# Two graph layers on one core: the sums of W and its transpose, made by VectorE in place of GpSimd

**Profile.** How to read it: one execution, slowest core, us unless ns; L and a number is a source line. 1 busy time by engine, 2 the same in 40 slices (tenths; PEclk the granted TensorE clock), 3 DMA queues, 4 the chain that set the end, 5 groups by cost and what they waited for, 6 DMA issues and landing times.

```text
span 1145.7 us, 13926 instructions
## 1 busy us (share of the span) xinstructions
PE 904.7 (79%) x4432; PEld 442.1 (39%) x4432; DVE 737.8 (64%) x1666; ACT 797.9 (70%) x1330; POOL 640.5 (56%) x397
## 2 busy tenths in 40 slices
PE   7798589884997859984998848979599867988556
PEld 3344534351443524442443614435144433445111
DVE  3732596639857397558866398663985568762663
ACT  5344369963899349973799438994499736995796
POOL 5974875557645586557755675465764567512001
PEclk9899689987998779977899679997799777997887
DMA  6866868775878767785687757886577856643563
GB/s 232 282 207 247 299 229 287 297 302 188 305 279 321 277 219 265 262 336 214 250 318 288 283 184 287 295 318 256 216 268 265 317 237 239 235 168 126 203 227 122
DMA packets 49786, 290.72 MB, mean 254 GB/s; under 512 B 5536, under 2 KB 7584, under 8 KB 23072
## 3 DMA queue, kind: packets, MB, share of 16 engines
q1 hardware_dynamic: 49712, 289.83, 68.5%
HBM read 285.61 MB, written 4.19 MB: 253 GB/s over the span
## 4 chain that ended last, share of the span: by engine, by line
PE 34%; ACT 23%; DVE 16%; issue 12%; POOL 9%; DMA 5%; ACTq 0%; DVEq 0%; SPq 0%; POOLq 0%
PE acc L916 12%; ACT left L646 7%; PE acc L822 7%; ACT adjt L709 7%; ACT adjt L717 6%; DVE k_rows L436 6%; POOL k_rows L332 5%; PE work L886 4%; DMA adjt<-adj_t 4%; DVE adjt L520 3%; PE work L896 3%; PE work L800 3%; POOL deg_inv L341 2%; PE work L874 2%; DVE adjt L522 1%
## 5 line engine op out<-in xcount | busy, mean ns | idle before, releaser
L332 POOL TENSOR_TENSOR k_rows<-pair 128x1024 f32<-128x1024 f32 (+1 forms) x192 | 372.1, 1945 | 86.6 <-DMA pair<-adj_pairs 66.2
L916 PE MATMUL acc<-adjt,weighed 128*64 128x512 f32 x1024 | 285.7, 683 | 64.7 <-ACT weighed L727 63.3
L709 ACT ACTIVATE adjt<-adjt,edge 128x2048 f32<-128x2048 f32 x128 | 256.2, 2002 | 20.1 <-DVE low_b L522 13.6
L341 POOL TENSOR_TENSOR deg_inv<-deg,minus_half 128x1 f32<-128x1 f32 x128 | 151.6, 1184 | 206.1 <-DVE deg L450 205.3
L436 DVE CUSTOM_DVE_ANT_0 k_rows<-k_rows,gate 128x1024 f32<-128x1024 f32 (+1 forms) x192 | 233.6, 1253 | 44.4 <-POOL k_rows L332 44.4
L717 ACT ACTIVATE adjt<-adjt,shift 128x2048 f32<-128x2048 f32 x128 | 256.1, 2001 | 0.1
L520 DVE CUSTOM_DVE_ANT_0 adjt<-adjt,src_row 128x1024 f32<-128x1024 f32 x128 | 190.8, 1491 | 90.0 <-ACT exps L699 61.6
L822 PE MATMUL acc<-k_rows,scaled 128*64 128x512 f32 (+3 forms) x640 | 190.0, 604 | 59.1 <-ACT scaled L656 59.1
L800 PE MATMUL work<-cst,k_rows 128*128 128x128 f32 x960 | 150.3, 290 | 45.4 <-DVE deg_part L436 25.8
L646 ACT ACTIVATE left<-work 128x512 f32<-128x512 f32 (+3 forms) x288 | 149.0, 527 | 48.9 <-PE work L800 32.1
L800 PEld LDWEIGHTS work<-cst,k_rows 128*128 128x128 f32 x960 | 106.0, 145 | 184.1 <-issue 121.8
(11 more groups left out here) (70 smaller groups left out, 801.0 us busy)
## 6 DMA issues: line engine op xcount, KB each, us to landing
adjt<-adj_t SPq DMA_DIRECT2D x128, 1024.0 KB, 5.7
pair<-adj_pairs SPq DMA_DIRECT2D x80, 1024.0 KB, 6.2
pair<-adj_pairs SPq DMA_DIRECT2D x16, 896.0 KB, 5.1
pair<-adj_pairs SPq DMA_DIRECT2D x16, 768.0 KB, 5.9
pair<-adj_pairs SPq DMA_DIRECT2D x16, 640.0 KB, 4.1
pair<-adj_pairs SPq DMA_DIRECT2D x16, 512.0 KB, 4.0
pair<-adj_pairs SPq DMA_DIRECT2D x16, 384.0 KB, 5.2
x_norm<-x_rows SPq DMA_DIRECT2D x8, 512.0 KB, 10.9
```

The costliest lines, as they stand in the source:

```text
L332: nc.gpsimd.tensor_tensor(k_rows[:, at:at + w], p[:, 0:w], p[:, w:2 * w], ALU.add).then_inc(s_sum, 1)
L341: nc.gpsimd.tensor_tensor(deg_inv[:, r:r + 1], deg[:, r:r + 1], minus_half[:, r:r + 1], ALU.pow).then_inc(s_deg, 1)
L709: nc.scalar.activation(a, a, ACT.Prelu, bias=edge[:, j:j + 1], scale=-1.0, alpha=STEEP).then_inc(s_steep, 1)
L916: m = pe.matmul(chunk_of(acc1, q), weighed[j % 2][:, :], adjt[j % ADJT_SLOTS][:, q * CHUNK:(q + 1) * CHUNK], start=(j == 0), stop=False)
```

**Timings so far.**

- median of 3 runs: 1147.43 us (1145.96 to 1150.88)
- the profiled execution, time and span: 1147.48 us, 1145.7 us
- PE busy: 904.7 us (79%)
- ACT busy: 797.9 us (70%)
- DVE busy: 737.8 us (64%)
- POOL busy: 640.5 us (56%), of it the sums (L332, x192) 372.1 us
- DMA: 290.72 MB, mean 254 GB/s
- mean granted TensorE clock: 0.868

**Computes.**

```python
# layer 0
Ws = 0.5 * (W + swapaxes(W, -1, -2))          # W = adj
K = Ws * sigmoid(U @ U.T)
d = rsqrt(maximum(K.sum(axis=-1), 1e-12))
y = w_scale * einsum('bnm,bmc->bnc', K * d[:, :, None] * d[:, None, :], h)
# layer 1
e = f_src[:, :, None] + f_dst[:, None, :]
dj = 0.8 * adj + 0.2 * e
att = softmax(where(dj > 0, dj, -1e12), axis=1)
y = relu(einsum('bij,bjo->bio', att, h))
# h is relu(layernorm(x)) ahead of each layer; x = x + y behind each
```

**Modification.** GpSimd's `sum_unit` is gone. VectorE's `k_unit` and `make_k` become `make_row`, which first adds the one or two units of a row and then applies their gates, with the waits that GpSimd had. Rows 0 to 5 of the batch after next are made whole in tiles 10 to 15 of a step (`MAKE_AHEAD_AT`), rows 6 and 7 of the next batch in tiles 1 and 2 (`MAKE_AT`), and rows 8 to 15 where they were. SyncE's loads follow the new order of the sums.

```diff
-K_IN = {r: [r] if r >= UNIT else [r + 1] if r + 1 < UNIT else [] for r in range(TILES)}
-SUM_IN = {r: UNITS_OF[r + 1] for r in range(UNIT - 1, TILES - 1)} | {2: [11, 12], 3: [13, 14], 4: [15]}
-SUMS_AHEAD_AT = {10: [0], 11: [1], 12: [2, 3], 13: [4], 14: [5, 6], 15: [7, 8]}
-SUMS_AHEAD_END = [9, 10]
-AHEAD = min(min(units) for units in SUM_IN.values())
+MAKE_AT = {1: [6], 2: [7]}
+MAKE_IN = {r: r for r in range(UNIT, TILES)}
+MAKE_AHEAD_AT = {10: [0], 11: [1], 12: [2], 13: [3], 14: [4], 15: [5]}
...
         @block.gpsimd
...
-            def sum_unit(b, n):
...
-                nc.gpsimd.tensor_tensor(k_rows[:, at:at + w], p[:, 0:w], p[:, w:2 * w], ALU.add).then_inc(s_sum, 1)
...
-            def row(b, r, units):
+            def row(b, r):
 
                 if r >= 2:
                     invert_degree(b, r - 2)
-                for n in units:
-                    sum_unit(b, n)
...
         @block.vector
...
-            def k_unit(b, n):
...
+            def make_row(b, r):
+
+                for n in UNITS_OF[r]:
+                    _, c0, c1 = UNITS[n]
+                    if r == UNIT:
+                        dve.wait_ge(s_filled, work_base(b) + TURN_AT[UNIT])
+                    if r >= UNIT:
+                        dve.wait_ge(s_mm0, TILES * b + r - UNIT + 1)
+                    elif n == 0 and b > 0:
+                        dve.wait_ge(s_filled, work_base(b - 1) + TURN_AT[TILES])
+                        dve.wait_ge(s_mm0, TILES * b - 3)
+                    elif r == 5 and c0 == r and b > 0:
+                        dve.wait_ge(s_mm0, TILES * b)
+                    dve.wait_ge(s_pair[n % PAIR_SLOTS], 16 * (len(UNITS) // PAIR_SLOTS * b + n // PAIR_SLOTS + 1))
+                    at, w = K_AT[r] + (c0 - r) * P, (c1 - c0) * P
+                    p = pair[n % PAIR_SLOTS]
+                    nc.vector.tensor_tensor(k_rows[:, at:at + w], p[:, 0:w], p[:, w:2 * w], ALU.add).then_inc(s_sum, 1)
+                for n in UNITS_OF[r]:
...
+                    nc.vector.tensor_tensor_reduce(k, k, gate[:, GATE_AT[r] + at:GATE_AT[r] + at + w],
+                                                   0.5, 0.0, ALU.mult, ALU.add,
+                                                   deg_part[:, col:col + 1]).then_inc(s_k, 1)
...
                     if l0 and j == J_SRC:
                         variance1(b + 1)
-                    if rows:
-                        make_k(b + 1, K_IN.get(rows[0], []))
+                    if l0:
+                        for r in MAKE_AT.get(j, []):
+                            make_row(b + 1, r)
+                    if rows and rows[0] in MAKE_IN:
+                        make_row(b + 1, MAKE_IN[rows[0]])
                     if j == TILES - 1:
                         flags(b)
                     for r in rows[1:]:
-                        make_k(b + 1, K_IN.get(r, []))
+                        if r in MAKE_IN:
+                            make_row(b + 1, MAKE_IN[r])
+                    if more:
+                        for r in MAKE_AHEAD_AT.get(j, []):
+                            make_row(b + 2, r)
                     if more and j == J_NEXT:
                         mean(b + 2)
                     if l0 and j == J_SRC:
                         columns(b + 1)
                     total(b, j - 1)
                 invert(b, TILES - 2)
...
-                if more:
-                    make_k(b + 2, [0])
                 finish(b)
...
                 if more:
                     variance(b + 2)
-                    make_k(b + 2, [1])
...
             residual(0)
-            make_k(1, [0])
+            make_row(1, 0)
             variance1(0)
+            make_row(1, 1)
             columns(0)
             edges(0)
             mean(1)
@@
             hidden_out(0)
             variance(1)
-            make_k(1, [1])
+            for r in range(2, 6):
+                make_row(1, r)
```

More of the change, by code:

```diff
@@ L83, with units_of_rows @@
            9: [14, 15], 10: [16], 11: [17]}
-K_IN = {r: [r] if r >= UNIT else [r + 1] if r + 1 < UNIT else [] for r in range(TILES)}
-SUM_IN = {r: UNITS_OF[r + 1] for r in range(UNIT - 1, TILES - 1)} | {2: [11, 12], 3: [13, 14], 4: [15]}
-SUMS_AHEAD_AT = {10: [0], 11: [1], 12: [2, 3], 13: [4], 14: [5, 6], 15: [7, 8]}
-SUMS_AHEAD_END = [9, 10]
-AHEAD = min(min(units) for units in SUM_IN.values())
+MAKE_AT = {1: [6], 2: [7]}
+MAKE_IN = {r: r for r in range(UNIT, TILES)}
+MAKE_AHEAD_AT = {10: [0], 11: [1], 12: [2], 13: [3], 14: [4], 15: [5]}
+def units_of_rows(rows):
+    return [n for r in rows for n in UNITS_OF[r]]
 J_RESID, J_CENTER, J_HIDDEN, J_SRC, J_NEXT = 12, 13, 14, 15, 14
@@ L269, in step @@
                     if l0:
-                        load_pairs_behind(b + 1, [n for r in ROWS_AT.get(j, []) for n in SUM_IN.get(r, [])], not more)
+                        rows = MAKE_AT.get(j, []) + [MAKE_IN[r] for r in ROWS_AT.get(j, []) if r in MAKE_IN]
+                        load_pairs_behind(b + 1, units_of_rows(rows), not more)
                     if j >= 2:
@@ L273, in step @@
                     if more:
-                        load_pairs_behind(b + 2, SUMS_AHEAD_AT.get(j, []), False)
+                        load_pairs_behind(b + 2, units_of_rows(MAKE_AHEAD_AT.get(j, [])), False)
                     if j == 4 and l0 and b > 0:
@@ L279, in step @@
                 load_adjt_behind(b, TILES - 2, not l0)
-                if more:
-                    load_pairs_behind(b + 2, SUMS_AHEAD_END[:1], False)
                 if l0:
                     load_adjt_behind(b, TILES - 1, False)
-                if more:
-                    load_pairs_behind(b + 2, SUMS_AHEAD_END[1:], False)
                 sp.wait_ge(s_out, b + 1)
@@ L302, in _ @@
             load_x(1)
-            load_pairs_behind(1, range(len(UNITS_OF[0]), AHEAD), False)
+            load_pairs_behind(1, units_of_rows(range(1, 6)), False)
             for b in range(BATCH - 2):
@@ L312, in _ @@
         def _(pool):
-            def sum_unit(b, n):
[L315 to L331, removed]
-                nc.gpsimd.tensor_tensor(k_rows[:, at:at + w], p[:, 0:w], p[:, w:2 * w], ALU.add).then_inc(s_sum, 1)
-            def sum_row(b, r):
-                for n in UNITS_OF[r]:
-                    sum_unit(b, n)
             def invert_degree(b, r):
@@ L385, in step @@
                         for r in ROWS_AT.get(j, []):
-                            row(b + 1, r, SUM_IN.get(r, []))
+                            row(b + 1, r)
                     if l0 and j == J_SRC:
                         invert_std(b + 1)
-                    if more:
-                        for n in SUMS_AHEAD_AT.get(j, []):
-                            sum_unit(b + 2, n)
                 lone(b)
@@ L394, in step @@
                     center(b + 2)
-                    sum_unit(b + 2, SUMS_AHEAD_END[0])
                     normalize(b + 2)
-                    sum_unit(b + 2, SUMS_AHEAD_END[1])
             nc.gpsimd.memset(minus_half[:, :], -0.5).then_inc(s_const, 1)
@@ L401, in _ @@
             center(0)
-            sum_row(0, 0)
             normalize(0)
-            sum_row(0, 1)
-            sum_row(0, 2)
             for r in range(2, TILES + 2):
[L407 to L411, removed]
+                row(0, r)
             invert_std(0)
-            sum_row(1, 2)
-            sum_row(1, 3)
             center(1)
-            sum_row(1, 4)
             normalize(1)
-            sum_unit(1, AHEAD - 1)
             for b in range(BATCH - 2):
@@ L426, in _ @@
         def _(dve):
-            def k_unit(b, n):
[L429 to L439, removed]
+            def make_row(b, r):
[15 more added lines that the diff above has]
+                for n in UNITS_OF[r]:
+                    _, c0, c1 = UNITS[n]
+                    dve.wait_ge(s_sum, len(UNITS) * b + n + 1)
+                    if b == 0:
+                        dve.wait_ge(s_drained, GATE_TURNS_BY[r])
+                    at, w = (c0 - r) * P, (c1 - c0) * P
+                    col = 6 * r + (1 if r >= UNIT or c0 > r else 0)
+                    k = k_rows[:, K_AT[r] + at:K_AT[r] + at + w]
+                    nc.vector.tensor_tensor_reduce(k, k, gate[:, GATE_AT[r] + at:GATE_AT[r] + at + w],
+                                                   0.5, 0.0, ALU.mult, ALU.add,
+                                                   deg_part[:, col:col + 1]).then_inc(s_k, 1)
@@ L450, in degree @@
                 nc.vector.tensor_scalar(deg[:, r:r + 1], deg[:, r:r + 1], 1e-12, None, ALU.max).then_inc(s_degc, 1)
[L452 to L455, removed]
             def mean(n):
@@ L606, in _ @@
             mean(0)
-            make_k(0, [0])
+            make_row(0, 0)
             variance(0)
-            make_k(0, [1])
+            make_row(0, 1)
             for r in range(1, TILES + 2):
@@ L612, in _ @@
                     degree(0, r - 2)
-                make_k(0, K_IN.get(r, []))
+                if r + 1 < UNIT:
+                    make_row(0, r + 1)
```

(5 more changed lines are left out.)

**Outcome.** Run time went up by 2.2%.

The changed kernel takes 1173.33 us (median of 4 runs, 1165.15 to 1180.0) against 1147.66 us of the kernel before: a ratio of 1.0217, with a 95% interval of 1.0131 to 1.0302. It is slower: the interval lies above 1, between 1.3% and 3.0%. The profiled execution took 1179.18 us, near the slow end of the four; its span is 1177.4 us, 31.7 us more than before.

What follows compares the result with a forecast made beforehand. One in-order engine holds the others up, GpSimd at a step's opening. Six steps gain a net 4.5 us each (27 us), the seventh 10 us, the prologue loses 8 us: 29 us less, near 1118 us, range 1085 to 1160 us.

Steps and rivals of the forecast that it cites:

- The last six tiles: Rows 0 to 5 add about 25 us on VectorE; 45 us must fit into 39.6 us, losing about 5.5 us per step.
- The way to a slower end: Transfers in the six tiles make VectorE wait, losing about 15 us per step, near 1175 us; slower had chance 0.18.
- The opening of a step: After the normalization, both GpSimd sums leave the chain, about 7.8 us, and VectorE skips rows 1 to 5: 10 us saved per step.
- The step that pays no price in its last tiles: The seventh step, which pays no tail, gains 10 us.
- The prologue: VectorE makes six rows of the second batch in line before the steps, losing perhaps 8 us.

**Why the prediction was wrong.**

**The main cause.** The change made the kernel 2.2% slower (1173.3 against 1147.7 us) because the pairs for the rows that VectorE now makes in a step's last six tiles were loaded late. SyncE issues in program order, and in those tiles the reload of a layer-1 tile, which waits for TensorE's gather, stands ahead of the loads of the next pairs. In one step, loads whose buffer was free stood 2.6 to 7.0 us behind it in three of the six tiles. VectorE then stood in the middle of a row, and the total of the previous tile, which ScalarE's weighing and the next gather need, stood behind that row. With those loads alone put ahead of the reload the kernel took 1137.0 us, 32 to 36 us less, and VectorE's waits for pairs fell from 50.7 to 6.5 us.

It takes both, the order and VectorE's rows. The same exchange in the kernel before gave 0.9977 of its time (0.9935 to 1.0018), though there too the loads of a step's last tiles stood behind the reload with their buffers free, for some 29 us a step summed over twelve loads, against 30 us in the changed kernel. And with the order as changed, but the sums of these rows left out but for a column, the kernel took 1146.4 us, 27 us less than with them.

**What failed in the sum.** The forecast was 29 us less; the profiled execution took 31.6 us more. Of the 60 us between, some 29 us come from the opening, 23 us from the last tiles and 8 us from the start of the program.

**The last six tiles.** It was forecast that 45 us of VectorE's work have to fit into 39.6 us, so 5.5 us are lost per step, 33 us in all. That takes for granted that VectorE never stands still there. Measured were 9.4 us in each of six steps, 56 us in all; in one step VectorE stood 9.1 us for pairs. The work itself was sized well enough: 25 us were to be added, and VectorE's busy time from tile 10 to the end of a step rose by 19 us; with the loads in order the loss was 3.3 us per step. Giving the sums of these rows back to GpSimd in the same tiles, with the order as changed, did not help: 1185.1 us.

**What the forecast had no term for: TensorE's clock.** In the last tiles of a step (means of six, one execution of each kernel) the granted clock was at the lower of its two levels, 1.2 GHz, for 26 us after the change, and for 18 us both before it and with the loads in order; TensorE was busy 50.7, 47.9 and 47.9 us there. In one step of the changed kernel the clock fell at 643.8 us, while TensorE stood still from 641.4 to 645.4 us behind the late row, and again at 664.3 us, at the end of a standstill of 4.8 us. The gather that ran from 668.0 us then took 3.44 us, against 1.96 us for the same eight products at the full 2.4 GHz, and it is the gather that SyncE waited for. So a part of the loss, up to 2.8 of the 6.1 us that the order is worth in a step, came by way of the clock; no run separates it.

**The way to a slower end was near the truth in its time, not in its mechanism.** It was forecast that VectorE may wait for pairs, to about 1175 us, because each tile calls for some three megabytes at 284 GB/s. Waits for pairs it was; but the same bytes in another order went through 32 to 36 us sooner, and during the gather from 668.0 to 671.5 us, at which SyncE stood with a pair's buffer free, nothing was transferred at all, so the rate was not what held them. That 1173 us came out so near is luck. It got a part of the 0.18 given to slower, too little: the queue's program order stood in the kernel, and it was not read against the waits.

**The opening of a step: the mechanism held, the size was half.** The forecast was 10 us saved per step by taking two sums, 7.8 us, off GpSimd's chain between normalization and degrees. The sums are gone from there, and at the third tile of the steps some 8 us are saved; but the tiles behind give part of it back, and 5.2 us are left at tile 10, 31 us in six steps in place of 60 us. In one such step ScalarE is busy 42.3 and TensorE 42.4 of the 45.0 us after the opening, so there is little more to be won there; that this is why a part was given back is argued, not shown, and no run tells the gain of GpSimd's missing sums from that of VectorE's missing rows. The step that pays no price in its last tiles gained 6.0 us, not the 10 us of the forecast.

**The prologue** was forecast to lose 8 us with six rows made in line, and the first opening behind it to win 10 us. Up to tile 10 of the first step the profiled execution lost 6.0 us, but five other executions, of kernels that are the same up to there, lie between -0.6 and +3.2 us, so most of these 6.0 us belong to that execution.

**Order and work together.** Sums on VectorE are worth having where they don't wait: with the loads in order it is 1137.0 us with VectorE adding and 1183.8 us with GpSimd adding the same rows in the same tiles. The forecast of 1118 us was not reached even then, mainly because the opening gave half: in that execution six openings gained 32 us in place of 60 us, while the last tiles lost 20 us, less than the 33 us of the forecast.

**What to carry to other kernels.**

When work moves to another place in an engine's program, move its loads in the issuing engine's program too, and ask of each issue what the wait ahead of it waits for: a load whose buffer is free can stand behind one that isn't due. Check what stands behind the moved work on its new engine: here a small total that two other engines need stood behind whole rows. A count of busy time against the length of a stretch is a bound, not a forecast, until each input's landing is dated too.

**What the runs showed of the hardware.**

The same gate on 128 x 1024 took 1.22 us on VectorE with no GpSimd instruction beside it (63 times in the changed kernel, none above 1.23 us) and up to 3.4 us beside one of GpSimd's sums; moving the sums cut VectorE's first half of the logits from a mean of 1491 to 1236 ns without a change to it. The second half of the logits, whose added operand `exps` is in PSUM, took 1.22 us with a GpSimd sum beside it too (75 times in the kernel before, none above 1.22 us). The Trainium skill, "SBUF — State Buffer", section "SBUF: two separate sides", says that a VectorE instruction with two SBUF inputs and a GpSimd one that reads SBUF take a shared port pair as a lock for a whole instruction and the other blocks. These rows agree, as far as they show longer gates and first halves beside GpSimd's sums, and second halves that are not.

The Trainium skill, "DMA: Bandwidth & Descriptors", section "Issuing engines are not separate DMA queues", says that starting transfers from several engines only saves the time to initiate them. No run here issued from a second engine; what the runs add is that the order of waits on one issuing engine was worth 32 to 36 us with the same bytes.
